# Routing chunks overlapped by one, scaling shared with ScalarE, one-hots by bulk comparison

### What is the reference?

```python
def reference(x, src, dst, ...):
    x = x + gnn(layernorm(x), edge_index, ...)      # attention over 50000 edges, then a dense feed-forward
    f = layernorm(x)                                # second normalization, x is (3125, 256)
    rh = relu(f @ router_w1 + router_b1)            # (3125, 128)
    p = softmax(rh @ router_w2 + router_b2)         # (3125, 6)
    top_w, top_i = top_k(p, 2)
    w = softmax(top_w)
    out_e = ((relu(relu(f @ w1[e] + b1[e]) @ w2[e] + b2[e])) @ w3[e] + b3[e])   # six experts
    return x + sum over the two chosen experts of w * out_e
```

### What was edited?

The chunk loop is skewed by one on all engines: VectorE takes the statistics of chunk m+1 before it normalizes chunk m, ScalarE copies the transposes and takes the relu of chunk m-1 within the round of chunk m, and TensorE forms the logits of chunk m-1 before the router product of chunk m. Of the four tiles of a chunk VectorE scales two and ScalarE two (x times rstd plus the negated mean times rstd); TensorE and the store wait for both. The one-hots of the high part are made by one comparison over all 50 tiles, those of the low part by five comparisons over ten tiles each. The half weighted by the lane is one VectorE product, the half weighted by the tile number is 50 ScalarE copies. The owner products, before 50 with 120 columns, are now 100 with 60 columns, the lane's 50 first.

```diff
--- before.py
+++ after.py
@@ -1328,9 +1328,12 @@
     posI = a.sb("posI", [P, 2 * NT], I32)
     hiI = a.sb("hiI", [P, 2 * NT], I32)
     hiF = a.sb("hiF", [P, 2 * NT])
-    loF = a.sb("loF", [P, 2 * NT])
     lo1 = a.sb("lo_hot", [P, 2 * NT, P], BF16)
-    hi1 = a.sb("hi_hot", [P, 2 * NT, 2, SLOTC], BF16)
+    hi1 = a.sb("hi_hot", [P, 2, 2 * NT, SLOTC], BF16)
+    hiP = a.sb("hi_lane", [P, 2 * NT, SLOTC], BF16)
+    hi16 = a.sb("hi16", [P, 2 * NT], BF16)
+    lo16 = a.sb("lo16", [P, 2 * NT], BF16)
+    nm = a.sb("ln_negmean", [P, NT])
     owner = a.sb("owner", [P, 2, SLOTC])
     row = a.sb("row", [P, SLOTC])
     empty = a.sb("empty", [P, SLOTC])
@@ -1378,17 +1381,25 @@
     exp_ready = a.sem("exp_ready")
     hits_ready = a.sem("hits_ready")
     ranked = a.sem("ranked")
-    hot_ready = a.sem("hot_ready")
+    rstd_ready = a.sem("rstd_ready")
+    x2_scaled = a.sem("x2_scaled")
+    slot_ready = a.sem("slot_ready")
+    hi_ready = a.sem("hi_ready")
+    hiP_ready = a.sem("hiP_ready")
+    hiA_ready = a.sem("hiA_ready")
+    lo_ready = a.sem("lo_ready")
     owner_done = a.sem("owner_done")
     block = a.ctx.enter_context(nc.Block())
 
     chunks = [(m, m % 2, min(MC, NT - m * MC)) for m in range(CHUNKS)]
     HOTG = 10
+    XV = 2
 
     @block.sync
     def _(sp):
         for m, k, tiles in chunks:
             sp.wait_ge(x2_ready, m + 1)
+            sp.wait_ge(x2_scaled, min(m + 1, N // W))
             sp.dma_start(io["x2"][m * W:m * W + tiles * P, :].rearrange("(j p) d -> p j d", p=P), x2[:, k, 0:tiles, :]).then_inc(x2_out[k], 16)
         sp.wait_ge(x2_out[0], 16 * ((CHUNKS + 1) // 2))
         sp.wait_ge(x2_out[1], 16 * (CHUNKS // 2))
@@ -1439,18 +1450,36 @@
                 act.wait_ge(l_done, m - 1)
             nc.scalar.activation(rh[:, k, 0:tiles * P], psR[:, 0:tiles * P], ACT.Relu, bias=wts["rb1"][:, 0:1]).then_inc(r_relu, 1)
 
+        def scale_x2(m, k, tiles):
+            act.wait_ge(rstd_ready, m + 1)
+            if m >= 2:
+                act.wait_ge(x2T_done, (m - 1) * DC)
+                act.wait_ge(x2_out[k], 16 * (m // 2))
+            for j in range(XV, tiles):
+                t = m * MC + j
+                last = nc.scalar.activation(x2[:, k, j, :], xN[:, t, :], ACT.Identity, bias=nm[:, t:t + 1], scale=rs[:, t:t + 1])
+            if tiles > XV:
+                last.then_inc(x2_scaled, 1)
+
         shift_y(*chunks[0])
         shift_y(*chunks[1])
         for m, k, tiles in chunks:
             ln_std(m, k, tiles)
+            if m >= 1:
+                copy_x2T(*chunks[m - 1])
+                router_relu(*chunks[m - 1])
             if m + 2 < CHUNKS:
                 shift_y(*chunks[m + 2])
-            copy_x2T(m, k, tiles)
-            router_relu(m, k, tiles)
+            scale_x2(m, k, tiles)
+        copy_x2T(*chunks[-1])
+        router_relu(*chunks[-1])
         act.wait_ge(arg_ready, 1)
         nc.scalar.activation(le[:], lg[:], ACT.Exp).then_inc(exp_ready, 1)
         act.wait_ge(arg_ready, 2)
         nc.scalar.activation(ew[:], dw[:], ACT.Exp).then_inc(exp_ready, 1)
+        act.wait_ge(hi_ready, 1)
+        for i in range(2 * NT):
+            nc.scalar.activation(hi1[:, 1, i, :], hi1[:, 0, i, :], ACT.Copy, scale=float(i + 1)).then_inc(hiA_ready, 1)
 
     @block.tensor
     def _(pe):
@@ -1465,6 +1494,7 @@
 
         def transpose_x2(m, k, tiles):
             pe.wait_ge(x2_ready, m + 1)
+            pe.wait_ge(x2_scaled, min(m + 1, N // W))
             for c in range(DC):
                 if m >= 1:
                     pe.wait_ge(x2T_ready, (m - 1) * DC + c + 1)
@@ -1493,19 +1523,25 @@
             transpose_x2(m, k, tiles)
             if m + 2 < CHUNKS:
                 transpose_y(*chunks[m + 2])
+            if m >= 1:
+                logits(*chunks[m - 1])
             router(m, k, tiles)
-            logits(m, k, tiles)
+        logits(*chunks[-1])
 
         pe.wait_ge(consts, 3)
         pe.wait_ge(hits_ready, 1)
         flat = hits[:].rearrange("p e j -> p (e j)")
         nc.tensor.matmul(psRank[:, 0:NEXP * NT], before[:], flat, start=True, stop=True)
         nc.tensor.matmul(psTot[:, 0:NEXP * NT], ones[:], flat, start=True, stop=True).then_inc(ranked, 1)
-        for g in range(2 * NT):
-            if g % HOTG == 0:
-                pe.wait_ge(hot_ready, g // HOTG + 1)
-            last = nc.tensor.matmul(psOwner[:, 0:2 * SLOTC], lo1[:, g, :], hi1[:, g, :, :].rearrange("p a c -> p (a c)"),
-                                    start=(g == 0), stop=(g == 2 * NT - 1))
+        pe.wait_ge(hiP_ready, 1)
+        for n in range(2):
+            for i in range(2 * NT):
+                if n == 0:
+                    pe.wait_ge(lo_ready, i // HOTG + 1)
+                else:
+                    pe.wait_ge(hiA_ready, i + 1)
+                last = nc.tensor.matmul(psOwner[:, n * SLOTC:(n + 1) * SLOTC], lo1[:, i, :], hiP[:, i, :] if n == 0 else hi1[:, 1, i, :],
+                                        start=(i == 0), stop=(i == 2 * NT - 1))
         last.then_inc(owner_done, 1)
 
     @block.vector
@@ -1529,7 +1565,7 @@
         c.mark(nc.vector.memset(reset[:, :, 0:1], 0.0))
         c.mark(nc.vector.tensor_scalar(valid[:], lane[:], float(NTAIL), None, ALU.is_lt))
 
-        for m, k, tiles in chunks:
+        def gather_stats(m, k, tiles):
             t0 = m * MC
             dve.wait_ge(yT_done, m + 1)
             for b in range(-(-tiles // 2)):
@@ -1545,14 +1581,26 @@
                 c.mark(nc.vector.bn_aggr(mv[:, j, :], st[:, j, :]))
             c.join()
             nc.vector.tensor_scalar(va[:, t0:t0 + tiles], mv[:, t0:t0 + tiles, 1], EPS, None, ALU.add).then_inc(var_ready, 1)
+
+        def normalize(m, k, tiles):
+            t0 = m * MC
+            t = slice(t0, t0 + tiles)
             dve.wait_ge(std_ready, m + 2)
-            c.link(nc.vector.reciprocal(rs[:, t0:t0 + tiles], sdv[:, t0:t0 + tiles]))
+            c.link(nc.vector.reciprocal(rs[:, t], sdv[:, t]))
+            c.link(nc.vector.scalar_tensor_tensor(nm[:, t], mv[:, t, 0], -1.0, rs[:, t], ALU.mult, ALU.mult))
+            apart(dve, rstd_ready)
             if m >= 2:
                 dve.wait_ge(x2T_done, (m - 1) * DC)
                 dve.wait_ge(x2_out[k], 16 * (m // 2))
-            for j in range(tiles):
+            for j in range(min(tiles, XV)):
                 last = nc.vector.tensor_scalar(x2[:, k, j, :], xN[:, t0 + j, :], mv[:, t0 + j, 0:1], rs[:, t0 + j:t0 + j + 1], ALU.subtract, ALU.mult)
             last.then_inc(x2_ready, 1)
+
+        gather_stats(*chunks[0])
+        for m in range(CHUNKS):
+            if m + 1 < CHUNKS:
+                gather_stats(*chunks[m + 1])
+            normalize(*chunks[m])
 
         dve.wait_ge(l_done, CHUNKS)
         over6 = lambda v: bcast(v.unsqueeze(2), [P, NT, NEXP])
@@ -1599,16 +1647,18 @@
         c.link(nc.vector.tensor_copy(posI[:], pos[:]))
         c.link(nc.vector.tensor_scalar(hiI[:], posI[:], 7, None, ALU.arith_shift_right))
         c.link(nc.vector.tensor_copy(hiF[:], hiI[:]))
-        c.link(nc.vector.scalar_tensor_tensor(loF[:], hiF[:], -float(P), pos[:], ALU.mult, ALU.add))
+        c.mark(nc.vector.scalar_tensor_tensor(lo16[:], hiF[:], -float(P), pos[:], ALU.mult, ALU.add))
+        c.mark(nc.vector.tensor_copy(hi16[:], hiF[:]))
+        c.join()
+        apart(dve, slot_ready)
+        c.link(nc.vector.tensor_tensor(hi1[:, 0, :, :], bcast(iota16[:, 0:SLOTC].unsqueeze(1), [P, 2 * NT, SLOTC]),
+                                       bcast(hi16[:].unsqueeze(2), [P, 2 * NT, SLOTC]), ALU.is_equal))
+        apart(dve, hi_ready)
+        nc.vector.tensor_scalar(hiP[:], hi1[:, 0, :, :], lane[:, 0:1], None, ALU.mult).then_inc(hiP_ready, 1)
         for g in range(0, 2 * NT, HOTG):
-            for i in range(g, g + HOTG):
-                c.mark(nc.vector.tensor_scalar(hi1[:, i, 1, :], iota16[:, 0:SLOTC], hiF[:, i:i + 1], float(i + 1), ALU.is_equal, ALU.mult))
-            c.join()
-            for i in range(g, g + HOTG):
-                c.mark(nc.vector.tensor_scalar(lo1[:, i, :], iota16[:], loF[:, i:i + 1], None, ALU.is_equal))
-            c.mark(nc.vector.tensor_scalar(hi1[:, g:g + HOTG, 0, :], hi1[:, g:g + HOTG, 1, :], 0.0, lane[:, 0:1], ALU.is_gt, ALU.mult))
-            c.join()
-            apart(dve, hot_ready)
+            t = slice(g, g + HOTG)
+            nc.vector.tensor_tensor(lo1[:, t, :], bcast(iota16[:].unsqueeze(1), [P, HOTG, P]),
+                                    bcast(lo16[:, t].unsqueeze(2), [P, HOTG, P]), ALU.is_equal).then_inc(lo_ready, 1)
         c.link(nc.vector.tensor_tensor(past_[:], bcast(tileNo[:].unsqueeze(2), [1, ETILES, NEXP]),
                                        bcast(ntile_in[0:1, :].unsqueeze(1), [1, ETILES, NEXP]), ALU.is_ge))
         c.link(nc.vector.tensor_reduce(eOf[:], past_[:], X, ALU.add))
```

### What does the profiler show before the change?

One profiled execution on the slowest core, in us unless ns is written; L12 is line 12 of the kernel. 1 busy time (PEld: TensorE's weight loads), 2 busy tenths in 40 slices (PEclk: granted clock), 3 DMA queues, 4 the chain that ended last, 5 costly groups with the idle time before them and its releaser, 6 DMA issues. The chain is left out here.

```text
span 1181.7 us, 16587 instructions
## 1 busy us (share of the span) xinstructions
PE 879.5 (74%) x3636; PEld 584.1 (49%) x3637; DVE 715.5 (61%) x1900; ACT 484.3 (41%) x1172; POOL 606.7 (51%) x591
## 2 busy tenths in 40 slices
PE   4698466778787786787786874989967339999960
PEld 2365243455454444454554552434455228888850
DVE  7666367677777787777777777841156552222216
ACT  0232746546546556546546540222133104444420
POOL 2011777777777777777777722200000026777730
PEclk9899568786767788768778677899978559999985
DMA  5011833333333333333333310080002012322338
GB/s 162 18 46 50 247 112 98 100 99 98 101 96 92 105 98 94 101 96 100 97 101 97 100 42 1 0 268 28 1 18 71 22 36 72 96 92 94 94 110 269
DMA packets 66843, 107.00 MB, mean 91 GB/s; under 512 B 16474, under 2 KB 49263, under 8 KB 66799
## 3 DMA queue, kind: packets, MB, share of 16 engines
q0 software_dynamic: 25728, 71.99, 21.7%
q1 hardware_dynamic: 41070, 34.50, 9.2%
HBM read 88.73 MB, written 17.72 MB: 90 GB/s over the span
## 5 line engine op out<-in xcount | busy, mean ns | idle before, releaser
L604 POOL DMA_INDIRECT steps_rows<-node_table,plan_step_srcI x416 | 445.1, 1070 | 135.5 <-issue 124.6
L970 PE MATMUL steps_psHome<-steps_rows,steps_hotHome 128*128 128x272 f32 x832 | 333.1, 537 | 10.8 <-DVE edges_home L755 6.5
L970 PEld LDWEIGHTS steps_psHome<-steps_rows,steps_hotHome 128*128 128x128 f32 x832 | 190.4, 255 | 69.7 <-DVE edges_home L755 26.3
L755 DVE TENSOR_TENSOR edges_home<-edges_home,steps_psHome 128x272 f32 x416 | 180.2, 433 | 71.4 <-PE steps_psHome L970 50.2
L648 ACT ACTIVATE steps_away<-plan_iota,plan_negRel 128x128 bf16<-128x128 f32 x416 | 132.3, 390 | 0.7 <-issue 0.3
L834 DVE TENSOR_TENSOR steps_rows<-steps_rows 128x1024 f32<-128x1024 f32 x104 | 126.9, 1220 | 0.3 <-ACT steps_rows L673 0.3
L1703 POOL DMA_INDIRECT experts_xg<-x_rows,dense_gatherI x60 | 67.4, 1124 | 114.1 <-POOLq L1882 96.2
L669 ACT COPY steps_hotT<-steps_psHot 128x512 bf16<-128x512 bf16 x104 | 55.7, 585 | 97.1 <-PE steps_psHot L927 97.1
L1710 POOL DMA_INDIRECT expert_rows<-experts_zo,dense_scatterI x60 | 59.6, 993 | 36.2 <-DVE experts_zo L1764 26.2
L251 PE MATMUL project_psQKV<-nodes_wqkv,project_xnT_ring 128*128 128x512 f32 (+1 forms) x200 | 70.2, 495 | 0.0
L651 ACT ACTIVATE steps_hot<-steps_away 128x512 bf16<-128x512 bf16 x104 | 65.5, 629 | 3.3
(11 more groups left out here) (302 smaller groups left out, 1274.7 us busy)
## 6 DMA issues: line engine op xcount, KB each, us to landing
steps_rows<-node_table,plan_step_srcI POOLq DMA_INDIRECT x416, 2.8
experts_z<-expert_rows SPq DMA_DIRECT2D x12, 512.0 KB, 8.7
node_table<-project_qkv SPq DMA_DIRECT2D x25, 132.0 KB, 1.7
edges_x_rows<-node_table SPq DMA_DIRECT2D x1, 3200.0 KB
edges_x_rows<-in_x_dram SPq DMA_DIRECT2D x1, 3072.0 KB
dense_xN<-in_x_dram SPq DMA_DIRECT2D x1, 3072.0 KB
dense_ew<-in_L_ffn_expert_w_dram SPq DMA_DIRECT2D x4, 768.0 KB
x_rows<-route_x SPq DMA_DIRECT2D x6, 512.0 KB, 2.9
```

What stands on the lines that cost most here:

```text
L604: pool.indirect_dma_start(rows[b % RING][:, s, 0:ROW], None, io["table"], bass.IndirectOffsetOnAxis(plan["srcI"][:, b * SB + s:b * SB + s ...
L755: nc.vector.tensor_tensor(h, h, psHome[(k * SB + s) % BANKS][:, 0:HOME], ALU.add).then_inc(home_added, 1)
L970: nc.tensor.matmul(psHome[(k * SB + s) % BANKS][:, 0:HOME], hotHome[:, s // G % 2, s % G, :], rows[k][:, s, :], start=True, stop=True).the ...
```

### How fast was the old version?

| | |
|---|---|
| median of 3 runs | 1184.71 us (1180.87 to 1185.37) |
| the profiled execution | 1183.42 us, span 1181.7 us |
| TensorE matmul busy | 879.5 us (74%) |
| VectorE busy | 715.5 us (61%) |
| ScalarE busy | 484.3 us (41%) |
| GpSimd busy | 606.7 us (51%) |
| granted TensorE clock, mean | 0.81 of full speed |

### What did the forecast say?

TensorE was taken to bound the chunk loop, with one idle gap per chunk. The loop at +3.3 us and the one-hots at about -0.3 us summed to +3 us: 1187.7 us, range 1179 to 1196.

### Did it help?

The edit cost 0.53% of the run time.

The changed kernel takes 1189.79 us in the median of 20 runs (1183.52 to 1194.33), the kernel before 1183.78 us in 20 runs beside it (1178.64 to 1188.73). The ratio is 1.0053, with a 95% interval of 1.0037 to 1.0069: about 6 us slower. The profiled execution took 1188.9 us, its span is 1187.1 us.

What follows compares the result with a forecast made beforehand.

Steps and rivals of the forecast that it cites:

- no change within 0.5%: Whole kernel: the forecast outcome of a time within 0.5% of before, chance 0.54.
- slower: Whole kernel: the forecast outcome of a longer time, beyond 0.5%, chance 0.32.
- The start: Start of the chunk loop: the second chunk's additions and statistics precede the first scaling, +3 us.
- The gap: TensorE's wait before a chunk's transposes: ScalarE's relu, shifts and two scalings in order make it about 2.95 us, from 2.46.
- the last two rounds: End of the chunk loop: the chunk without a shift gains 0.8 us, the short last one about 2.2.
- The logits on TensorE's path: Chunk loop: the logits, free inside the gap before, move behind it, some 0.5 us per chunk.
- the forecast of the loop: Whole chunk loop: later start, longer gaps and moved logits, less gains in the last rounds, make +3.3 us.
- Scaling on ScalarE: Chunk loop: half of VectorE's scaling leaves the gap, but transposes wait for ScalarE's two scalings, estimated at 0.85 us.
- The one-hots: One-hots and owner products: 12.6 us on VectorE, then 1.2 and 5.9 us of products; net about -0.3 us.
- the price of a product: TensorE's second pass of owner products: 50 more at 0.118 us each, 5.9 us.
- The strongest way in which it could have ended faster: 16-bit comparisons twice as fast as the 32-bit row, denser loop holding the higher clock: near 1177 us; no separate chance.

Runs made afterwards that it cites:

- the first record: The profiled execution of the changed kernel, nothing edited: 1188.9 us, with a chunk loop of 71.2 us.
- the second record: The changed kernel executed once more with nothing edited: 1186.27 us, with a chunk loop of 66.5 us.

### Why the time came out in the forecast range, with two steps wrong by several us

The measured outcome is a kernel 6 us slower (1189.79 against 1183.78 us, ratio 1.0053). The main cause is the skewed chunk loop: with that loop alone, and the one-hots of before, the kernel was slower by 0.81% (0.54 to 1.09), some 9.6 us, and the one-hot part gives back 5.0 us in the trace (20.12 to 15.10 us) and about 3 us by the timed runs of the one-hots alone (ratio 0.9974, 0.9942 to 1.0006). In the loop, TensorE now stands idle for 25.6 us instead of 17.8. Of these 7.8 us, 3.0 are a later start; most of the rest is that its gap before the transposes of a chunk grew from 2.46 to 3.17 us and that the router's logits, which had filled a part of the gap, now run behind it. The measured time fell inside the forecast range of 1179 to 1196 us and on the side of the forecast of 1187.7 us, although "no change within 0.5%" had been called likelier than "slower". It came near by luck in part: the loop was forecast 6 us too short (+3.3 against some +9.6) and the one-hots 3 to 5 us too long, and the two mistakes offset each other.

**The start, right.** The forecast said that the first transposes of the normalized rows come 3 us later, since the second chunk's statistics now go first. From the stage's first instruction to those transposes it was 10.94 us before (865.26 to 876.20) and 13.98 after (866.54 to 880.52): +3.04.

**The gap, nearly right.** The forecast said that relu, two shifts and two scalings run in order on ScalarE and that TensorE waits about 2.95 us per chunk instead of 2.46. It was 3.17 to 3.18 us. The term that was short is the scalings: two took 1.08 us, not 0.85. For the last two rounds, from transposes to transposes, the forecast had gains of 0.8 and 2.2 us; they were 0.01 and 1.25 us in the first record and 0.54 and 2.90 us in the second, where the clock was higher.

**The logits on TensorE's path, mis-sized.** The forecast named this step but priced it at 0.5 us per chunk. At full clock the router product starts 0.8 us later behind the transposes, and 1.57 us later where the clock was at its lower level and eight logits products took 1.71 us. With the logits alone moved back into the gap, the kernel came to 0.9968 of before (0.9939 to 0.9997) and the loop from 66.5 or 71.2 us to 61.1; a round at full clock fell from 7.77 to 6.99 us. This order is thus a cause of the loss, worth about 3.9 us over five rounds at full clock (an estimate, five times 0.78). It is not the only one, and the pieces do not simply add: keeping the logits where they are and taking the scalings off ScalarE recovered as much (below). At full clock one round of the loop was 6.31 us before (893.15 to 899.46) and 7.77 after (890.10 to 897.87 in a second record of the changed kernel): +1.46, of which 0.7 are the longer gap and 0.8 the logits, where the forecast had +1.0. As an estimate, three such rounds add 1.4 us to the forecast of the loop and make it +4.7, near the +4.9 of the second record, although only one round of that record had the full clock throughout.

**The granted clock, missed.** The forecast of the loop, +3.3 us, had no term for it. The same instructions took 71.2 us in one record at a granted 0.69 and 66.5 us in another at 0.76, with router products of 3.76 us (892.67 to 896.45, granted 0.50, the level of 1.2 GHz) or 1.96 us (from 914.99, granted 1.00, 2.4 GHz). So +4.9 us over the 61.6 of before came at a mean clock above the 0.72 of before, and 4.7 more in the record at the lower one; TensorE's idle time was nearly the same in both, 25.4 and 25.6 us. The Trainium skill, "TensorE: Matmul & The Clock Gate", section "What's actually happening", says that the throttled state is the default and that activity releases it. The trace agrees in the coarse: 0.50 in the 12.8 us in which TensorE has two products. Inside the loop it differs: the product from 892.67 ran at 0.50 with TensorE busy without a gap since 888.92, and the idle gap that followed had 0.90. With the scalings put before the shifts, the gap was only 1.76 us and the granted clock yet 0.67. Whether the skewed order causes the slow pattern, and how often each pattern occurs, stays open.

**Scaling on ScalarE, confirmed as a cost.** With the skew kept and VectorE scaling all four tiles, the wait after a slow router product fell to 0.30 us, the loop to 59.5 us and the kernel to 0.9971 of before (0.9952 to 0.999). ScalarE's half bought nothing: VectorE was busy 29.7 of 71.2 us in the loop and had room on average, ScalarE's place in the order did not. In rounds with a fast router product the transposes still waited 2.8 us, then for VectorE.

**The one-hots, mis-sized.** The forecast said -0.3 us: 12.6 us on VectorE, then 1.2 us for the last ten products and 5.9 us for the second pass. VectorE needed 11.9 (950.55 to 962.46), the last ten 0.68 and the second pass 2.59 us. The step that failed is the price of a product: 0.118 us was taken from a group of ten products of 120 columns (1.18 us), while a group of ten of 60 columns took 0.68 us, and 50 of them in a row took 2.59 us, 0.052 each. (The forecast's own terms, 12.6 + 1.2 + 5.9, add up to the 19.7 us of before, so they give no change rather than -0.3 us.) Nothing is seen of the loading of 128x128 weights for each product: the loads ran beside the products, busy 2.52 of the 2.59 us. The 16-bit bulk comparison cost about what the 32-bit row had let expect: 3.28 us for 3000 elements, 1.09 ns each, against 1.19. By that row it would have been 3.6 us; the forecast wrote 3.3. The Trainium skill, "VectorE: DVE Perf Modes", section "What auto-detection actually checks", wants every tensor 16-bit and at step 1 or -1 for the double rate of a two-input operation, and one of the inputs here is a broadcast with step 0; the trace agrees, at 1.09 ns per element, though no run changed the step alone. The one-input product over the same 3000 elements took 1.00 us, under a third.

**The strongest way in which it could have ended faster** was a double rate of the comparisons and a higher clock in a denser loop. The first did not come: 1.09 ns per element. The second came in one record and not in the other (0.76 and 0.69 granted, 0.72 before), and the loop was longer in both.

### What carries over to other kernels?

When a loop is skewed, write down for each in-order engine what now stands between the end of one chunk and the start of the next: work that was free inside a wait (here the logits) costs its full time once it is moved behind the wait. Before half of a step is given to a second engine, check that this engine reaches the work, in its own order, before the first engine would have finished it alone. And price a small matmul from its own columns: with half the columns the products took about half the time here, even with a weight load for each. Fewer than 60 columns were not measured, and the loads were already busy for nearly all of that time.

### What did the runs show that was not expected?

- The same loop has repeatable lengths with different clock patterns: 61.56 and 61.58 us for the loop of before in two kernels, 66.53 and 66.50 us for the skewed loop in two, and 71.23 us in a third record of it. One trace of it does not give its typical time.
- In the eight traces the routing stage began anywhere from 864.09 to 874.18 us, although all the code ahead of it is the same. A kernel's whole time therefore varies by more than the 6 us of this change for reasons outside it, and it takes many runs, or a stage's own window, to see the change.
- 50 ScalarE copies of 128x60 took 7.22 us in a row, 0.144 us each, although the record of one lasts 0.236 us: they overlap. The forecast had assumed 0.25.
